# Inverse real transform: real and imaginary parts of the half spectrum on two column tiles

## The diff under test

The first product of a real plane becomes four matmuls: for each of the two halves of the contraction, one on columns 0 to 63 of the array (frequencies 0 to 63, the real result) and one on columns 64 to 127 (frequencies 1 to 64, the imaginary result). Each has 128 moving columns. The result is 128 partitions by 128 columns, so the copy is half as wide, and the second product is one matmul over 128 partitions. The real result of frequency 64 has to come out where the imaginary one of that frequency would lie, so VectorE multiplies column 64 of the spectrum by i beforehand: three operations on 128 x 16 elements for each image.

```diff
-        inv2 = sb("inv2", [HALFW, 2, SIDE])
+        inv2 = sb("inv2", [P, SIDE])
+        swap = sb("swap", [P, 16])
...
                     def first(c, out):
-                        n, at, w = (SIDE, c * SIDE, ifrac) if c < 16 else (HALFW, FRAC + (c - 16) * HALFW, inv1)
+                        if c < 16:
+                            for k in range(2):
+                                mm = nc.tensor.matmul(out[:, 0:256], z[:, k, c * SIDE:(c + 1) * SIDE], ifrac[:, k, :], start=(k == 0), stop=(k == 1))
+                            return mm
+                        at = FRAC + (c - 16) * HALFW
                         for k in range(2):
-                            mm = nc.tensor.matmul(out[0:n, 0:256], z[:, k, at:at + n], w[:, k, :], start=(k == 0), stop=(k == 1))
+                            for h in range(2):
+                                mm = nc.tensor.matmul(out[HI * h:HI * h + HI, 0:SIDE], z[:, k, at + h:at + h + HI], inv1[:, k, h * SIDE:(h + 1) * SIDE], start=(k == 0), stop=(k == 1), skip_group_check=True)
                         return mm

                     def second(c, out):
-                        n, w, cols = (P, ifrac, 256) if c < 16 else (HALFW, inv2, SIDE)
-                        for k in range(2):
-                            mm = nc.tensor.matmul(out[:, 0:cols], tb[c % 2][0:n, k * SIDE:(k + 1) * SIDE], w[:, k, :], start=(k == 0), stop=(k == 1))
-                        return mm
+                        if c < 16:
+                            for k in range(2):
+                                mm = nc.tensor.matmul(out[:, 0:256], tb[c % 2][:, k * SIDE:(k + 1) * SIDE], ifrac[:, k, :], start=(k == 0), stop=(k == 1))
+                            return mm
+                        return nc.tensor.matmul(out[:, 0:SIDE], tb[c % 2][:, 0:SIDE], inv2[:], start=True, stop=True)
...
-                        m = rows(n)
-                        nc.scalar.copy(tb[n % 2][0:m], ps_a[n % 2][0:m, 0:256]).then_inc(between, 1)
+                        w = columns(n)
+                        nc.scalar.copy(tb[n % 2][:, 0:w], ps_a[n % 2][:, 0:w]).then_inc(between, 1)
...
-                    copy_between(base, lambda n: P if n < 16 else HALFW, then)
+                    copy_between(base, lambda n: 2 * SIDE if n < 16 else SIDE, then)
...
                         dve.wait_ge(ang_a, i * 2 + (2 + SEED))
-                        v.tensor_tensor(w, a, mo[:, 0, :], ALU.mult).then_inc(ang_v, 1)
+                        mark(v.tensor_tensor(w, a, mo[:, 0, :], ALU.mult))
+                        linked()
+                        re, im = (z[:, k, FRAC + HALFW - 1:ALL:HALFW] for k in range(2))
+                        mark(v.tensor_copy(swap[:], re))
+                        linked()
+                        mark(v.tensor_scalar(re, im, -1.0, None, ALU.mult))
+                        linked()
+                        v.tensor_copy(im, swap[:]).then_inc(ang_v, 1)
...
-    inv2 = np.stack([twice * cos[:HALFW], -twice * sin[:HALFW]], 1) / N**2
+    inv2 = np.concatenate([twice[:N // 2] * cos[:N // 2], -twice[1:N // 2] * sin[1:N // 2], cos[N // 2:HALFW]]) / N**2
```

More of the change, by code:

```diff
@@ L1402, in _, with copy_between @@
                 act.wait_ge(const_in, 16 * 9)
-                def copy_between(base, rows, then):
+                def copy_between(base, columns, then):
                     for n in range(32):
@@ L1447, in then @@
                             sine(late)
-                    copy_between(base, lambda n: P, then)
+                    copy_between(base, lambda n: 2 * SIDE, then)
                     act.wait_ge(taken, base + (32 + SEED))
```

## The computation

```python
fre = jnp.fft.rfft2(x_1)                       # 128 x 65 complex, each plane
fm, fp = (jnp.abs(fre), jnp.angle(fre))
mo = _c1x1(fm, conv_1_w, conv_1_b)
po = _c1x1(fp, conv_1_w, conv_1_b)
x_1o = jnp.fft.irfft2(jax.lax.complex(mo * jnp.cos(po), mo * jnp.sin(po)), s=(H, W))
...
return _c1x1(jnp.concatenate([x_0o, ifrft, x_1o], axis=1), conv2_w)
```

## Baseline

| | before |
|---|---|
| median of three runs | 8104.86 us |
| profiled execution, its own time | 8112.85 us |
| its span | 8111.2 us |
| TensorE busy | 6556.8 us (81%) |
| VectorE busy | 2752.5 us (34%) |
| ScalarE busy | 2281.7 us (28%) |
| one inverse pass, fractional half (6884.0 to 6932.7 us) | 48.7 us, TensorE busy 45.77 |
| the same, real half (6932.7 to 6966.0 us) | 33.3 us, TensorE busy 30.79 |
| the forward pass behind it (6966 to 7061 us) | 95 us, TensorE busy 63.06 |

### One profiled run, no edit

The page is one execution under the profiler, slowest core; times in us unless marked ns, Lnnn a source line. Parts: engine busy times, 40 slices in busy tenths (PEclk is TensorE's granted clock), DMA queues, the critical chain, the costliest instruction groups (busy, mean ns, idle before and its releaser), DMA issues. The chain is left out here.

```text
span 8111.2 us, 211248 instructions
## 1 busy us (share of the span) xinstructions
PE 6556.8 (81%) x86718; PEld 3421.9 (42%) x86718; DVE 2752.5 (34%) x4762; ACT 2281.7 (28%) x4814; POOL 1625.6 (20%) x2950
## 2 busy tenths in 40 slices
PE   0299899988989889998998898997664687888667
PEld 0144444444444444444444444444112454555333
DVE  7522222222222222222222222222003666676534
ACT  0133333332333233333333233332112333333210
POOL 0022212222222222222222222221000013333331
PEclk9999999999999999999999999998776899898778
DMA  8698989988889889898998889998994457777768
GB/s 345 215 223 217 223 197 224 219 201 217 220 207 225 215 203 220 217 225 195 219 222 202 217 212 211 230 228 200 247 247 111 90 140 219 212 221 216 208 198 267
DMA packets 1117502, 1728.22 MB, mean 213 GB/s; under 512 B 208893, under 2 KB 869166, under 8 KB 1090894
## 3 DMA queue, kind: packets, MB, share of 16 engines
q1 hardware_dynamic: 943502, 1210.91, 60.4%
q0 software_dynamic: 160320, 459.05, 20.5%
q10 hardware_dynamic: 12736, 44.06, 1.8%
HBM read 600.61 MB, written 293.86 MB: 110 GB/s over the span
## 5 line engine op out<-in xcount | busy, mean ns | idle before, releaser
L475 PE MATMUL ps_cv<-pa,mats 32*32 32x260 f32 x67584 | 1689.7, 400 | 443.1 <-issue 309.0
L407 POOL DMA_DIRECT2D gp<-gq x2112 | 1138.6, 558 | 4470.4 <-DVE gq L682 3843.9
L499 PE MATMUL ps_out<-gp,wout 128*128 128x256 f32 (+1 forms) x8448 | 1519.3, 385 | 59.6 <-issue 59.0
L682 DVE TENSOR_TENSOR gq<-ps_cv,gq 128x260 f32<-128x260 f32 (+1 forms) x2176 | 754.9, 410 | 2235.5 <-PE ps_cv L475 2228.1
L475 PEld LDWEIGHTS ps_cv<-pa,mats 32*32 32x32 f32 x67584 | 881.7, 105 | 1330.0 <-issue 1111.5
L499 PEld LDWEIGHTS ps_out<-gp,wout 128*128 128x128 f32 (+1 forms) x8448 | 1060.8, 163 | 509.4 <-issue 288.9
L450 PE MATMUL ps_in<-xs,wcur 128*128 128x512 f32 x2048 | 1134.3, 677 | 28.8 <-DVE bcur L724 24.5
L586 ACT ACTIVATE gq<-ps_cv 128x260 f32<-128x260 f32 (+1 forms) x2176 | 645.5, 384 | 1536.0 <-PE ps_cv L475 1532.2
L563 ACT ACTIVATE ha<-ps_in,bcur 128x512 f32<-128x512 f32 x1024 | 650.6, 688 | 1260.9 <-PE ps_in L453 1260.9
L696 DVE TENSOR_TENSOR xr<-ps_out,xr 128x512 f32<-128x512 f32 (+2 forms) x400 | 270.4, 676 | 1688.5 <-PE ps_out L499 1679.3
L450 PEld LDWEIGHTS ps_in<-xs,wcur 128*128 128x128 f32 x2048 | 371.8, 202 | 567.3 <-issue 479.3
(11 more groups left out here) (158 smaller groups left out, 4342.8 us busy)
## 6 DMA issues: line engine op xcount, KB each, us to landing
pa<-ha SPq DMA_DIRECT2D x2048, 130.0 KB
gp<-gq POOLq DMA_DIRECT2D x2048, 130.0 KB
pa<-ha SPq DMA_DIRECT2D x2048, 129.5 KB
st_x<-x SPq DMA_DIRECT2D x32, 3072.0 KB, 9.8
yin<-y_scratch SPq DMA_DIRECT2D x64, 1536.0 KB, 9.2
xs<-x SPq DMA_DIRECT2D x128, 512.0 KB
xr<-x SPq DMA_DIRECT2D x120, 512.0 KB
y_scratch<-xr SPq DMA_DIRECT2D x120, 512.0 KB, 5.5
```

The lines of the kernel that those rows point to most:

```text
L407: pool.dma_start(gp[q][:, 2 * c + n, pos, 0:w], gq[pos:P:4, c, 4 * n:4 * n + 4, 0:w]).then_inc(g_in[c], 16)
L475: mm = nc.tensor.matmul(ps_cv[i][B * j:B * j + B, 0:w], mats[B * i:B * i + B, dr, 8 * k + u, :], pa[B * i:B * i + B, k, u, dr * W:dr * W + w],
L499: mm = nc.tensor.matmul(out[at, lo * n:(lo + 1) * n].rearrange("p (r qy w) -> p r qy w", qy=1 if tail else 2, w=PC), wout[:, a, P:P + Q] i ...
L682: ins = nc.vector.tensor_tensor(g, ps_cv[i][:, 0:w], g, ALU.mult)
```

## Forecast, written ahead of the run

TensorE was taken as the limit in the second half of each inverse pass. Step savings of 82 us, less 16 (ScalarE), 16 (DMA) and 1 (VectorE), gave 49 us: 8056 us, range 8025 to 8095.

## On the chip

The kernel needs nearly the same time, 0.39% less.

The changed kernel takes 8097.61 us (median of 20 runs, 8051.59 to 8115.45). The kernel before, timed beside it, takes 8127.54 us (20 runs, 8103.6 to 8153.77). The ratio is 0.9961, with a 95% interval of 0.995 to 0.9973: 32 us less, between 22 and 41.

The account below looks back on a forecast made before the run.

Parts of the forecast that it names:

- the time was likeliest within 1%: Whole kernel: chance 0.83 of a time within 1%, 0.13 of faster by over 1%, 0.04 of slower by over 1%.
- a step of the real half falls by 0.64 us: Second half of each inverse pass: first product 0.85 to 0.43 us, second 0.43 to 0.21; 82 us for 128 steps.
- the halves run side by side: New first product: its two array halves overlap, as in the block product on 64-column tiles, so it takes about 0.43 us.
- The rival of hidden loads that stop being hidden: Each step's eight weight loads and eight short matmuls run serially, unhidden: 0.3 us more a step, 40 us, 8145 us; no separate chance.
- The 2 us an image for ScalarE's long operations: Real half: long squares and root (2.8 us each) hold up copies, faster steps hide less; 16 us off the gain.
- The 2 us an image for DMA: Same output traffic in 10 us less returns as waits for block data; 16 us off the gain.
- The 0.6 us for the three VectorE operations: Three small operations delay the last image's regrouping by about 0.6 us, covered elsewhere; counted as 1 us off the gain.

## Looking back

### Why the prediction was wrong

**The direction was right, the time was not in the range.** 8056 us in a range of 8025 to 8095 was forecast, a gain of 49 us. The kernel takes 8097.61 us, a gain of 32 us by the ratio (22 to 41). That the time was likeliest within 1% held. That it came so near to the range is partly luck, as the sum below shows.

**The step that failed: a step of the real half falls by 0.64 us.** The prediction took both products at their streaming time, 0.43 and 0.21 us, and put nothing down for passing from one to the other. The plain step fell from 1.31 us to 1.00 us, the mean over the last image's fifteen steps from 1.89 to 1.53, so by 0.36 us and not 0.64. The main cause is the change of tile shape between the two products. The first runs on tiles of 128 x 64, the second on the full 128 x 128, so TensorE changes shape twice a step. Each time the next weight load starts only with its matmul, after a gap, which makes the first product 0.59 us and the second 0.42 us. With the second product put on the same column tiles, the loads ran ahead again and the step took 0.66 us, the forecast's figure nearly to the hundredth. With the second product of the kernel before put on column tiles, at the same streaming time, there were two shape changes a step where there had been none, and its plain step grew from 1.31 to 1.59 us. With the second product halved but both products on the full shape (a kernel that leaves the imaginary part out), the second took 0.22 us, so neither its size nor its weight loads make it 0.42 us. The Trainium skill's page "TensorEngine Tiling (Array Packing)" says under Tiling Modes, Key Properties, that changing the tiling mode, not just the tile, drains the TensorE. These traces agree, as far as they show it: no weight load runs ahead over a change of shape, and two changes cost 0.35 us a step between the changed kernel and the one with both products on column tiles, 0.28 us where they were put into the kernel before.

**That the halves run side by side held.** It was read from the block product of the output stage, whose halves take different rows of the array as well as different columns. The new product's halves share their rows, and with one tile shape throughout it took 0.44 us of the 0.43 forecast. The block product could also have shown the price: the kernel before changes shape at each one, and its step with a block is 1.16 us longer (2.47 less 1.31), where the block streams as long as a first product, about 0.85 us.

**The rival of hidden loads that stop being hidden was half right.** It was named as the way to a slower kernel: eight loads and eight matmuls one behind another. Their number isn't what costs: with both products on column tiles there are twelve of each a step instead of ten, and the plain step took 0.66 us instead of 1.00. What stops the loading ahead is the change of shape.

**The 2 us an image for ScalarE's long operations held, but by luck.** Between the last image, which has none, and a loop image the span of ScalarE's sixteen copies, first to last, grew by 2.50 us before (30.85 less 28.35) and by 4.40 us after (27.39 less 22.99), 1.9 us more. But the step had fallen little more than half as far as forecast. With both products on column tiles, where it fell the whole way, the difference is 7.71 us (26.84 less 19.13), 5.2 us more than before. So the shape changes cost less in the loop than in the plain step: without them the sum of the eight images' spans is another 13.5 us lower (191.2 us against 204.7), not 0.35 us for each of 128 steps, or 45 us.

**The 2 us an image for DMA came, as waits for block data.** 16 us were forecast for the eight images. In one trace of each kernel, from 6100 us on, TensorE waited for the mixing stage's rows (`mp`) and for block data (`bc`). Before:

```profile
PE ps_c L1373 <- DMA mp<-polar_scratch: 85.8, 5, 37.1
...
PE ps_d L1284 <- DMA bc<-cat_scratch: 23.0, 5, 8.0
```

After:

```profile
PE ps_c L1383 <- DMA mp<-polar_scratch: 65.3, 6, 36.2
...
PE ps_d L1285 <- DMA bc<-cat_scratch: 41.3, 10, 7.7
```

The columns are us in all, times and longest. Waits for block data grew by 18.3 us. The other traces bear this out: these waits are 37.6 to 45.8 us in the three other kernels whose real half is shorter, and 25.2 us in the one whose real half is longer, that with the second product of the kernel before put on column tiles. The waits for the mixing stage's rows fell by 20.5 us. That is not shown to come from the change, as they are only 67.4 us in that last kernel too, which isn't faster than the kernel before.

**The 0.6 us for the three VectorE operations held.** They take the spectrum's last column and last 0.6 us in the last image.

**The sum, with the step put right.** 128 steps at 0.36 us are 46 us; less 1.9 us in each of the six images that have ScalarE's long operations, and 0.6 us, that leaves 34 us. The traces show 31.1 us for fifteen of the sixteen steps, and the timing 32 us. But the 18.3 us of waits for block data come off too, which leaves 16 us, so the agreement is in part chance. In the two traces the stretch from the loop's first copy to the end of the kernel fell from 1938.6 to 1891.7 us, by 47 us: 16 us more than the real halves, as other waits fell by more than those for block data grew. Besides the 20.5 us for the mixing stage's rows, 22.7 us of gaps at the forward passes' products, which the trace before puts down to issue, have no such entry after. Which of this the timed runs share, and so where 16 of their 32 us come from, stays open.

**The base was low as well.** The forecast subtracted from 8104.86 us, a median of three runs; twenty runs give 8127.54 us. The first layer, whose code no kernel here touches, scatters as much: the second norm's root, where the second layer begins, starts at 5630 us in the trace before, 5676 us after and 5624 to 5650 us in the traces of the four kernels tried afterwards. A gain of 49 us from the base of twenty runs would have been 8079 us; a gain of 32 us from the base of three, 8073 us. Either lies in the range; both errors together left it by 3 us.

### What to carry to other kernels

Before splitting a product over column tiles, look at what TensorE does next: if its neighbours keep the full shape, each boundary costs some 0.14 to 0.18 us here (half of 0.28 and of 0.35), nearly as much as halving the second product saved (0.22 us), so put neighbouring products on the same tiles. In a trace the price shows as a weight load that starts together with its matmul, where it otherwise starts ahead of it. A gain per step is to be taken from stretches with and without other engines' long operations, as the shortest step says little about the disturbed ones.

### What was not expected

Halving the second product alone, in a kernel that leaves the imaginary part out, brought the plain step from 1.31 to 1.09 us; the column tiles with all that they need brought it only from there to 1.00 us. With one tile shape for both it is 0.66 us where nothing disturbs it, but in the loop the span of an image's copies fell only from 27.39 to 26.84 us in most images: in one such stretch (26.17 us) TensorE waits 3.1 us for copies held up by ScalarE's long operations and 3.1 us for VectorE's additions, where in the changed kernel these were 1.5 and 2.4 us.
